# LoRA product with a gate on one Trainium2 core: weight loads spread over 128 partitions, setup work moved, GpSimd subtractions halved

## Chip, cores and metric

The kernel runs on one core of one Trainium2 chip. The metric is the device time of one execution in microseconds (us), lower is better. Three runs of the kernel before took 1516.53, 1519.27 and 1520.31 us, median 1519.27 us.

## The reference

`x` is 8 x 512 x 2048 (item, row, column), float32. Each item b picks one of 16 matrices of 2048 x 2048 by an index, multiplies, and adds the residual. A second part takes a mean over the first `length` columns of every row, filters these means along the rows with five taps, and multiplies by one plus a sigmoid.

```python
def l0(x, adapter_ids, weight):
    w = weight[adapter_ids]
    return jnp.einsum('bsi,boi->bso', x, w)

def l1(x, length, conv_w):
    mask = (jnp.arange(T)[None, :] < length[:, None])
    y = jnp.einsum('bet,bt->be', x, mask) / length[:, None]
    yc = conv1d(y, conv_w, padding=2)
    return x * sigmoid(yc)[:, :, None]

x = x + l0(x, ids, weight)
x = x + l1(x, lengths, conv_w)
```

## The kernel before, in words

The work is written by hand, one instruction stream for each engine, with semaphores between them. It goes in 16 steps n: item b = n // 2, and within it pair p = n % 2 of output chunks (a chunk is 512 of the 2048 output columns). A step handles two chunks c = 0 and 1 with a Strassen-like scheme: 22 units of work (table ORDER), some plain ("C", c, w), some products ("P", r, v) of sums and differences of blocks. Float32 operands are split into a high and a low part and TensorE multiplies high by high, low by high and high by low.

**Loads.** Weights and x lie in memory with the contraction along the row, so they must be turned. They come in pieces of 1 MB: z = 0 to 3 of a chunk, 128 rows of the matrix each. A piece goes to one of three buffers `raw`, on whose partition 32q + b and place c lies the part q (512 columns, 2 KB) of row 32c + b. SP issues four DMAs of 256 KB for a piece (L234), one for each q. So each of them writes 32 partitions, q's quarter of the buffer, with four runs of 2 KB on each. There are 32 pieces of x and 128 of weights, 640 DMAs. SP issues them in the order of `pieces`, and before a piece it waits until the piece three before it has been turned (semaphore `turned`, L232). Behind the weights of chunk 1 and after three pieces of the next chunk, it issues the residual, x itself in its natural layout, two DMAs of 1 MB for each pair, 128 partitions each (L247). The results are stored by ACT's queue, also 1 MB each.

**VectorE (DVE)** turns each piece with two 32 x 32 block transposes (L328), of which `wblk` and `wcl` (or `xs` for x) come. `turn_chunk(n, 1)` may begin when GpSimd has made the low part of unit ("C", 0, 3), since `wcl` is used again; `turn_chunk(n + 1, 0)` when it has made that of ("C", 1, 3) of step n, and when the last differences of blocks (L400) are made. The same engine makes the low parts of x (L362, L369), sums of x (L374), the low parts of four units (L395), and adds products from PSUM to the residual (L428). It starts with two setup routines: `prepare_lengths` (18 tiny instructions) and `prepare_band` (9 instructions on 128 x 384), in which every instruction waits for the one before. They wait for the small inputs `len_i` and `taps`; `band` is also made from an iota that GpSimd put into the first columns of `x1`, the buffer into which the residual comes later.

**ScalarE (ACT)** rounds every unit's weights to the high part in a ring of three buffers (L583), and **GpSimd (POOL)** makes the low part, weight minus high part, of 18 of the 22 units (`lo_w` at L757, instruction L760), 128 x 1024 each, 288 in all. **TensorE (PE)** waits for the high part of a unit, multiplies, waits for the low part and multiplies again (L814, L816, L823 for plain units, L850, L852, L858 for products).

The lines on which the load rests:

```python
x_v = x.rearrange("n (z c b) (q i) -> n z q b c i", z=ZS, b=BLK, q=QUADS)
...
                for q in range(QUADS):
                    sp.dma_start(raw[s % RAWS][BLK * q:BLK * (q + 1)],
                                 source[:, q].rearrange("n b c i -> (n b) c i")).then_inc(raw_loaded[s % RAWS], 16)
```

Of the kernel before, what the change touches and what calls it, by code (L numbers as in the profile page):

```python
# [5 lines left out]
ALU = mybir.AluOpType  # L6
ACT = mybir.ActivationFunctionType
AX_X = mybir.AxisListType.X
F32 = mybir.dt.float32
# [5 lines left out]
BLK = 32  # L15
QUADS = P // BLK
ROWS = 512
# [21 lines left out]
RING = 3  # L39
# [22 lines left out]
def lora_gate_program(nc, x, adapter_ids, lengths, weight, conv_w, out):  # L62
# [6 lines left out]
    CHUNKS = OUT_DIM // ROWS  # L69
    ST = S // P  # L70
    PAIRS = CHUNKS // 2
    N = B * PAIRS
    PAIR_COLS = 2 * ROWS
    ZS = 4
    RAWS = 3
    LOAD_INC = 16 * QUADS

    x_v = x.rearrange("n (z c b) (q i) -> n z q b c i", z=ZS, b=BLK, q=QUADS)
    w_v = weight.rearrange("a (m z c b) (q i) -> a m z q b c i", m=CHUNKS, z=ZS, b=BLK, q=QUADS)
    res_v = x.rearrange("n (h t p) (r j) -> n r h p t j", h=2, p=P, r=PAIRS)  # L80
    out_v = out.rearrange("n (h t p) (r j) -> n r h p t j", h=2, p=P, r=PAIRS)

# [50 lines left out]
    with ExitStack() as ctx:  # L133
# [91 lines left out]
        @block.sync  # L225
        def _(sp):
            sp.dma_start(ids[:, :], adapter_ids.rearrange("(a n) -> a n", a=1)).then_inc(ids_loaded, 16)

            def load(name, source):
                s = PIECE[name]  # L230
                if s >= RAWS:
                    sp.wait_ge(turned, 2 * (s - RAWS + 1))  # L232
                for q in range(QUADS):
                    sp.dma_start(raw[s % RAWS][BLK * q:BLK * (q + 1)],  # L234
                                 source[:, q].rearrange("n b c i -> (n b) c i")).then_inc(raw_loaded[s % RAWS], 16)

            def load_x(b, z):
                load(("x", b, z), x_v[bass.ds(b, 1), z])

            def load_w(n, c, z, adapter):  # L240
                load(("w", n, c, z), w_v[bass.ds(adapter, 1), PAIRS * (n % PAIRS) + c, z])

            def load_residual(b, p):
                for h in (1, 0):
                    if b > 0:
                        sp.wait_ge(stored[p][h], b * 16)
                    sp.dma_start(x1[:, 2 * h:2 * h + 2, p * PAIR_COLS:(p + 1) * PAIR_COLS],  # L247
                                 res_v[bass.ds(b, 1), p, h].rearrange("n p t j -> (n p) t j")
                                 ).then_inc(residual_loaded[p][h], 16)

            def adapter_of(b):
                return sp.value_load(ids[0:1, b:b + 1], min_val=0, max_val=ADAPTERS - 1)

            load_x(0, 0)
            sp.wait_ge(ids_loaded, 16)
            adapter = adapter_of(0)
            load_w(0, 0, 0, adapter)
            for z in range(1, ZS):
                load_x(0, z)
                load_w(0, 0, z, adapter)  # L260
            for n in range(N):
                b, p = n // PAIRS, n % PAIRS
                for z in range(ZS):
                    load_w(n, 1, z, adapter)
                if p == 0:
                    load_residual(b, 0)
                if p == PAIRS - 1 and n + 1 < N:
                    for z in range(ZS):
                        load_x(b + 1, z)
                    adapter = adapter_of(b + 1)  # L270
                if n + 1 < N:
                    for z in range(RAWS):
                        load_w(n + 1, 0, z, adapter)
                if p == 0:
                    load_residual(b, 1)
                if n + 1 < N:
                    for z in range(RAWS, ZS):
                        load_w(n + 1, 0, z, adapter)
            for p in range(PAIRS):
                for h in range(2):  # L280
                    sp.wait_ge(stored[p][h], B * 16)

        @block.vector
        def _(dve):
# [29 lines left out]
            def prepare_band():  # L314
                term = junk[:, 0:3, :].bitcast(F32)
                distance = x1[:, 0, 0:3 * P].rearrange("p (n m) -> p n m", n=3)
                dve.wait_ge(iota_ready, 2)
                chain(nc.vector.tensor_scalar(band[:, :, :], distance, 0.0, taps[:, 0:1],
                                              ALU.is_equal, ALU.mult))
                for j in range(1, TAPS):  # L320
                    chain(nc.vector.tensor_scalar(term, distance, float(j), taps[:, j:j + 1],
                                                  ALU.is_equal, ALU.mult))
                    chain(nc.vector.tensor_tensor(band[:, :, :], band[:, :, :], term, ALU.add))
# [170 lines left out]
                    masked_sums(b, range(2, ST), "b21")  # L494
                    row_means(b)

            prepare_lengths()
            prepare_band()
            for z in range(ZS):
                turn_x(0, z)  # L500
                turn_w(0, 0, z)
            for u in range(4):
                lo_plain_x(0, u)
            make_s1(0)

            for n in range(N):
                b, p = n // PAIRS, n % PAIRS
# [240 lines left out]
        def _(pool):  # L748
# [8 lines left out]
            def lo_w(n, u):  # L757
                g = unit(n, u)
                pool.wait_ge(hi_ready, g + 1)
                nc.gpsimd.tensor_tensor(ring_lo[:, g % RING, :], unit_source(u),  # L760
                                        ring_hi[:, g % RING, :].bitcast(F32), ALU.subtract).then_inc(lo_pool, 1)

            def lo_x(b, r, source):
                hi, lo = AREA[r]
# [167 lines left out]
```

## Time and profile before

| | us |
|---|---|
| median of three runs | 1519.27 |
| the profiled execution, its own time | 1520.14 |
| its span, first to last instruction | 1518.3 |
| TensorE busy with matmuls | 1356.5 (89%) |
| VectorE busy | 1117.4 (74%) |
| GpSimd busy | 833.0 (55%) |
| ScalarE busy | 590.1 (39%) |

The profile is of one execution. Busy time of an engine is a sum over its instructions. The DMA engines (16 for the core) have a share of busy time of their own, and the profile counts their packets, one for each contiguous run, and one of 4 bytes for each engine that reports its part of a transfer as done. The granted clock of TensorE was 0.968 of full speed over the span. What the profile calls landing is the time from the issue of a DMA to its completion, with the time in which it stands behind others.

### The profile page before, as it was taken

What the parts mean: (1) busy time and instruction counts of PE and PEld (TensorE: products, weight loads), DVE (VectorE), ACT (ScalarE), POOL (GpSimd) and SP (SyncE); (2) the same over time, 40 slices, a digit from 0 to 9 for tenths busy, and PEclk for the clock granted to TensorE, in tenths of its full rate; (3) what the DMA queues carried; (4) which work ended last, traced back from release to release, by engine and by line L of the source; (5) the groups of instructions that cost most, each with busy time, mean ns of one, the idle gap of its engine ahead of it and who ended that gap; (6) DMA issues with size and microseconds to landing.
All of it is one profiled execution on the core that took longest, in us unless ns stands there. A gap on an engine that the chain in (4) does not pass through costs nothing.

```text
span 1518.3 us, 16297 instructions
## 1 busy us (share of the span) xinstructions
PE 1356.5 (89%) x5808; PEld 1106.4 (73%) x5808; DVE 1117.4 (74%) x859; ACT 590.1 (39%) x714; POOL 833.0 (55%) x320
## 2 busy tenths in 40 slices
PE   0779998899989998899997999889988999989995
PEld 0658876788777887678876888668876788767884
DVE  5984877858887598866888578884877858887552
ACT  0433325433344343433344333443334533354333
POOL 0746456564647456563764647646456554647461
PEclk9989999899999999999999999999999999999998
DMA  9575576756855866848569566685586666865602
GB/s 203 118 205 111 111 168 179 208 126 131 176 178 166 181 131 133 238 126 189 112 139 249 138 140 138 169 240 119 122 176 179 189 138 131 175 183 151 139 1 111
DMA packets 109939, 235.97 MB, mean 155 GB/s; under 512 B 11554, under 2 KB 11554, under 8 KB 109858
## 3 DMA queue, kind: packets, MB, share of 16 engines
q1 hardware_dynamic: 100866, 201.37, 58.4%
q10 hardware_dynamic: 8992, 33.56, 5.9%
q8 instruction: 46, 0.75, 0.2%
q14 instruction: 35, 0.29, 0.1%
HBM read 201.33 MB, written 33.55 MB: 155 GB/s over the span
## 4 chain that ended last, share of the span: by engine, by line
PE 45%; DVE 23%; DMA 12%; issue 9%; POOL 6%; SPq 2%; ACT 1%; DVEq 1%; ACTq 0%
PE psum L814 8%; PE psum L823 8%; PE psum L816 8%; PE psum L858 7%; PE psum L852 7%; PE psum L850 7%; DMA raw<-weight 7%; POOL ring_lo L760 6%; DVE wblk L400 4%; DVE x L428 3%; DMA raw<-x 3%; DVE ring_lo L395 3%; DVE xs L374 2%; DVE wcl L328 2%; SPq L234 2%
## 5 line engine op out<-in xcount | busy, mean ns | idle before, releaser
L760 POOL TENSOR_TENSOR ring_lo<-wcl,ring_hi 128x1024 fp32r<-128x1024 f32 x128 | 334.0, 2622 | 493.8 <-ACT ring_hi L583 493.8
L760 POOL TENSOR_TENSOR ring_lo<-wblk,ring_hi 128x1024 fp32r<-128x1024 f32 x160 | 433.5, 2719 | 163.9 <-ACT ring_hi L583 163.9
L814 PE MATMUL psum<-ring_hi,xc_hi 128*128 128x512 f32 x1024 | 409.7, 400 | 81.8 <-DVE xc_lo L362 46.2
L583 ACT CAST ring_hi<-wblk 128x1024 fp32r<-128x1024 f32 x224 | 235.5, 1054 | 521.3 <-PE psum L823 239.4
L816 PE MATMUL psum<-ring_hi,xc_lo 128*128 128x512 f32 x1024 | 407.1, 398 | 0.0
L850 PE MATMUL psum<-ring_hi,xs 128*128 128x512 f32 x896 | 355.4, 397 | 0.0
L852 PE MATMUL psum<-ring_hi,xs 128*128 128x512 f32 x896 | 354.6, 396 | 0.0
L328 DVE STREAM_TRANSPOSE wblk<-raw 128x1024 f32<-128x1024 f32 x128 | 156.4, 1222 | 211.1 <-DMA raw<-weight 125.8
L858 PE MATMUL psum<-ring_lo,xs 128*128 128x512 f32 x896 | 248.3, 400 | 49.9 <-DVE ring_lo L395 47.2
L814 PEld LDWEIGHTS psum<-ring_hi,xc_hi 128*128 128x128 f32 x1024 | 197.2, 193 | 130.2 <-ACT ring_hi L583 46.9
L428 DVE TENSOR_TENSOR x<-psum,x 128x1024 f32<-128x1024 f32 x144 | 173.6, 1214 | 134.3 <-PE psum L858 117.6
L823 PE MATMUL psum<-ring_lo,xc_hi 128*128 128x512 f32 x1024 | 258.1, 391 | 0.0
L858 PEld LDWEIGHTS psum<-ring_lo,xs 128*128 128x128 f32 x896 | 170.3, 192 | 92.9 <-DVE ring_lo L395 51.9
L400 DVE TENSOR_TENSOR wblk<-wblk 128x1024 f32<-128x1024 f32 x128 | 224.6, 1773 | 10.4 <-POOL ring_lo L760 6.5
L816 PEld LDWEIGHTS psum<-ring_hi,xc_lo 128*128 128x128 f32 x1024 | 197.3, 193 | 41.2
L583 ACT CAST ring_hi<-wcl 128x1024 fp32r<-128x1024 f32 x128 | 133.1, 1051 | 238.1 <-DVE wcl L328 121.5
L823 PEld LDWEIGHTS psum<-ring_lo,xc_hi 128*128 128x128 f32 x1024 | 193.5, 189 | 40.5
L850 PEld LDWEIGHTS psum<-ring_hi,xs 128*128 128x128 f32 x896 | 172.6, 193 | 36.8
L852 PEld LDWEIGHTS psum<-ring_hi,xs 128*128 128x128 f32 x896 | 172.4, 192 | 36.7
L328 DVE STREAM_TRANSPOSE wcl<-raw 128x1024 f32<-128x1024 f32 x128 | 153.8, 1202 | 0.0
L374 DVE TENSOR_TENSOR xs<-xs 128x1024 f32<-128x1024 f32 x32 | 92.2, 2883 | 0.5
L639 ACT ACTIVATE junk<-x 128x512 bf16<-128x512 f32 x96 | 60.4, 629 | 66.2 <-DVE x L428 63.2
(44 smaller groups left out, 625.0 us busy)
## 6 DMA issues: line engine op xcount, KB each, us to landing
raw<-weight SPq DMA_DIRECT2D x512, 256.0 KB, 8.3
raw<-x SPq DMA_DIRECT2D x128, 256.0 KB, 8.3
x<-x SPq DMA_DIRECT2D x32, 1024.0 KB, 6.5
out<-x ACTq DMA_DIRECT2D x32, 1024.0 KB, 4.3
ids<-adapter_ids SPq DMA_DIRECT2D x1, 0.0 KB
len_i<-lengths ACTq DMA_DIRECT2D x1, 4.0 KB, 2.6
taps<-conv_w ACTq DMA_DIRECT2D x1, 2.5 KB, 4.4
```

The costliest lines, as they stand in the source:

```text
L328: nc.vector.transpose(to.rearrange("p t (c b) -> p t c b", b=BLK), raw[s % RAWS][:, :, g * HALF:(g + 1) * HALF].rearrange("p c (t i) -> p ...
L374: nc.vector.tensor_tensor(area32(to), area32(a), area32(c), op).then_inc(s_made, 1)
L400: nc.vector.tensor_tensor(wblk_half(to, v), wblk_half(a, v), wblk_half(c, v), ALU.subtract).then_inc(t_made, 1)
L428: nc.vector.tensor_tensor(part_of, psum[:, acc], part_of, ALU.add).then_inc(acc_read, 1)
L583: nc.scalar.copy(ring_hi[:, g % RING, :], unit_source(u)).then_inc(hi_ready, 1)
L760: nc.gpsimd.tensor_tensor(ring_lo[:, g % RING, :], unit_source(u), ring_hi[:, g % RING, :].bitcast(F32), ALU.subtract).then_inc(lo_pool, 1)
L814: nc.tensor.matmul(acc, xc_hi[:, 2 * w + k, rows], hi, start=first(t) and k == 0, stop=False, skip_group_check=True)
L816: nc.tensor.matmul(acc, xc_lo[:, 2 * w + k, rows], hi, start=False, stop=False, skip_group_check=True)
L823: mm = nc.tensor.matmul(acc, xc_hi[:, 2 * w + k, rows], ring_lo[:, g % RING, k * ROWS:(k + 1) * ROWS], start=False, stop=last and k == 1, ...
L850: nc.tensor.matmul(psum[:, acc, h, :], xs[:, hi, 2 * v + j, rows], w_hi, start=first and v == 0 and j == 0, stop=False, skip_group_check=True)
L852: nc.tensor.matmul(psum[:, acc, h, :], xs[:, lo, 2 * v + j, rows], w_hi, start=False, stop=False, skip_group_check=True)
L858: mm = nc.tensor.matmul(psum[:, acc, h, :], xs[:, hi, 2 * v + j, rows], ring_lo[:, g % RING, j * ROWS:(j + 1) * ROWS], start=False, stop=v ...
```

## The change

The four DMAs of a piece are cut another way: one for each c. Each writes one run of 2 KB on all 128 partitions. In memory its source is the 32 rows 32c to 32c + 31 whole; it is walked with the part q outermost, then the row b, then the 512 columns, since partition 32q + b takes part q of row b. The bytes, their places in `raw`, the size of a DMA (256 KB) and their number are as before. `prepare_lengths` and `prepare_band` stand behind the first turns and `make_s1(0)`. `lo_w` on GpSimd makes each low part in two instructions of 512 columns, of which the second signals.

```diff
-    LOAD_INC = 16 * QUADS
-
-    x_v = x.rearrange("n (z c b) (q i) -> n z q b c i", z=ZS, b=BLK, q=QUADS)
-    w_v = weight.rearrange("a (m z c b) (q i) -> a m z q b c i", m=CHUNKS, z=ZS, b=BLK, q=QUADS)
+    LOAD_INC = 16 * ZS
+
+    x_v = x.rearrange("n (z c b) (q i) -> n z c q b i", z=ZS, b=BLK, q=QUADS)
+    w_v = weight.rearrange("a (m z c b) (q i) -> a m z c q b i", m=CHUNKS, z=ZS, b=BLK, q=QUADS)
...
-                for q in range(QUADS):
-                    sp.dma_start(raw[s % RAWS][BLK * q:BLK * (q + 1)],
-                                 source[:, q].rearrange("n b c i -> (n b) c i")).then_inc(raw_loaded[s % RAWS], 16)
+                for c in range(ZS):
+                    sp.dma_start(raw[s % RAWS][:, c, :],
+                                 source[c]).then_inc(raw_loaded[s % RAWS], 16)
 
             def load_x(b, z):
-                load(("x", b, z), x_v[bass.ds(b, 1), z])
+                load(("x", b, z), [x_v[bass.ds(b, 1), z, c].rearrange("n q b i -> (n q) b i") for c in range(ZS)])
 
             def load_w(n, c, z, adapter):
-                load(("w", n, c, z), w_v[bass.ds(adapter, 1), PAIRS * (n % PAIRS) + c, z])
+                load(("w", n, c, z), [w_v[bass.ds(adapter, 1), PAIRS * (n % PAIRS) + c, z, e].rearrange(
+                    "n q b i -> (n q) b i") for e in range(ZS)])
...
-            prepare_lengths()
-            prepare_band()
             for z in range(ZS):
                 turn_x(0, z)
                 turn_w(0, 0, z)
             for u in range(4):
                 lo_plain_x(0, u)
             make_s1(0)
+            prepare_lengths()
+            prepare_band()
...
-                nc.gpsimd.tensor_tensor(ring_lo[:, g % RING, :], unit_source(u),
-                                        ring_hi[:, g % RING, :].bitcast(F32), ALU.subtract).then_inc(lo_pool, 1)
+                for k in range(2):
+                    half = slice(k * ROWS, (k + 1) * ROWS)
+                    last = nc.gpsimd.tensor_tensor(ring_lo[:, g % RING, half], unit_source(u)[:, half],
+                                                   ring_hi[:, g % RING, half].bitcast(F32), ALU.subtract)
+                last.then_inc(lo_pool, 1)
```

The order of SP's queue is the same; the shape with which a load writes its buffer is not (partitions x runs x elements). The first rows of SP's queue before:

```order
L227 DMA ids<-adapter_ids 1x8
L234 DMA raw<-x 32x4x512 x4
L252 TENSOR_LOAD ids [waits ids_loaded]
L252 ISA x2
L234 ISA
L234 DMA raw<-weight 32x4x512
```

and after the change:

```order
L227 DMA ids<-adapter_ids 1x8
L234 DMA raw<-x 128x1x512 x4
L253 TENSOR_LOAD ids [waits ids_loaded]
L253 ISA x2
L234 ISA
L234 DMA raw<-weight 128x1x512
```

Each load now writes 128 partitions, in the same place of the queue; the rows show the written side only, the read side is in the diff.

VectorE at the program's start, before (the setup routines end with the rows on `band`):

```order
L312 COPY weigh<-len_inv 128x8 [waits setup_steps]
L318 TENSOR_SCALAR band<-x,taps 128x384 [waits iota_ready,setup_steps]
L321 TENSOR_SCALAR junk<-x,taps 128x384 [waits setup_steps]
L323 TENSOR_TENSOR band<-band,junk 128x384 [waits setup_steps]
...
L328 STREAM_TRANSPOSE xs<-raw 128x8x128 [waits raw_loaded0,setup_steps]
```

and after:

```order
L329 STREAM_TRANSPOSE wblk<-raw 128x8x128 [waits raw_loaded1]
L329 STREAM_TRANSPOSE wcl<-raw 128x8x128 [waits raw_loaded1]
L363 TENSOR_TENSOR xc_lo<-xs,xc_hi 128x1024 [waits x_hi_ready] x4
L375 TENSOR_TENSOR xs<-xs 128x1024 [waits turned]
L295 MEMSET mean 128x6 [waits consts_loaded]
...
L324 TENSOR_TENSOR band<-band,junk 128x384 [waits setup_steps]
L375 TENSOR_TENSOR xs<-xs 128x1024 [waits setup_steps]
L375 TENSOR_TENSOR xs<-xs 128x1024 [waits s_made] x2
L329 STREAM_TRANSPOSE wblk<-raw 128x8x128 [waits raw_loaded2,lo_pool]
```

The 27 setup instructions moved from ahead of the first turn to between the first of the four sums of x (L374 before, L375 now) and the other three.

## Rows read from the trace of the kernel before

**Rows 1.** The page: busy time of the engines, and the span in 40 slices.

```profile
PE 1356.5 (89%) x5808; PEld 1106.4 (73%) x5808; DVE 1117.4 (74%) x859; ACT 590.1 (39%) x714; POOL 833.0 (55%) x320
DMA  9575576756855866848569566685586666865602
```

**Rows 2.** The page: the chain that ended last; then the waits of the whole span.

```profile
PE 45%; DVE 23%; DMA 12%; issue 9%; POOL 6%; SPq 2%; ACT 1%; DVEq 1%; ACTq 0%
...
DVE wblk L328 <- DMA raw<-weight: 125.8, 34, 7.2
```

**Rows 3.** The page: DMA packets, queues (q1 is SP's, q10 ACT's), issues and landing.

```profile
DMA packets 109939, 235.97 MB, mean 155 GB/s; under 512 B 11554, under 2 KB 11554, under 8 KB 109858
...
q1 hardware_dynamic: 100866, 201.37, 58.4%
q10 hardware_dynamic: 8992, 33.56, 5.9%
...
raw<-weight SPq DMA_DIRECT2D x512, 256.0 KB, 8.3
raw<-x SPq DMA_DIRECT2D x128, 256.0 KB, 8.3
x<-x SPq DMA_DIRECT2D x32, 1024.0 KB, 6.5
out<-x ACTq DMA_DIRECT2D x32, 1024.0 KB, 4.3
```

**Rows 4.** DMA rates in 40 slices of 0 to 46 us, and SP's queue there.

```profile
GB/s 0 9 111 246 239 221 221 224 216 221 219 228 208 228 144 134 264 212 221 224 224 223 226 224 228 212 230 217 228 224 228 212 232 216 228 221 232 210 240 205
...
q1 hardware_dynamic: 5195, 9.47, 98.0%
```

**Rows 5.** DMA rates in 40 slices of 80 to 100 us: two residual loads, then weights.

```profile
GB/s 426 410 426 393 410 418 389 254 209 209 217 217 246 229 221 221 217 242 225 217 213 234 229 234 217 213 242 225 221 217 225 234 229 225 229 250 266 279 369 401
```

**Rows 6.** Stretches: length, busy of PE, PEld, DVE, ACT, POOL, clock, DMA share, GB/s.

```profile
0.00:46.20 46.20, 0.00 (x0) 0.02 (x1) 27.17 (x44) 3.53 (x4) 1.41 (x9) 1.00 0.98 206
...
120.00:140.00 20.00, 20.00 (x90) 16.57 (x89) 10.26 (x9) 4.22 (x4) 11.40 (x5) 1.00 0.45 98
```

**Rows 7.** Timeline of VectorE, first items: start, length, instruction, idle before it.

```profile
5.61 0.06 DVE L294 MEMSET mean<- 128x6 f32 x1 [5.61 <-DMA taps<-conv_w]
...
13.84 2.37 DVE L328 STREAM_TRANSPOSE xs<-raw 128x1024 f32<-128x1024 f32 x2
...
63.00 6.65 DVE L374 TENSOR_TENSOR xs<-xs 128x1024 f32<-128x1024 f32 x2
...
80.69 1.20 DVE L328 STREAM_TRANSPOSE wcl<-raw 128x1024 f32<-128x1024 f32 x1
...
127.57 1.23 DVE L328 STREAM_TRANSPOSE wblk<-raw 128x1024 f32<-128x1024 f32 x1
...
138.91 1.20 DVE L328 STREAM_TRANSPOSE wcl<-raw 128x1024 f32<-128x1024 f32 x1
...
151.82 1.25 DVE L328 STREAM_TRANSPOSE wblk<-raw 128x1024 f32<-128x1024 f32 x1 [7.84 <-POOL ring_lo L760]
```

**Rows 8.** Timeline of VectorE: the last piece of the program is turned.

```profile
1436.75 1.25 DVE L328 STREAM_TRANSPOSE wblk<-raw 128x1024 f32<-128x1024 f32 x1 [3.76 <-DMA raw<-weight]
```

**Rows 9.** Groups of instructions, GpSimd: busy us, mean ns of one, idle before.

```profile
L760 POOL TENSOR_TENSOR ring_lo<-wblk,ring_hi 128x1024 fp32r<-128x1024 f32 x160 | 433.5, 2719 | 163.9 <-ACT ring_hi L583 163.9
L760 POOL TENSOR_TENSOR ring_lo<-wcl,ring_hi 128x1024 fp32r<-128x1024 f32 x128 | 334.0, 2622 | 493.8 <-ACT ring_hi L583 493.8
...
L751 POOL IOTA x<- 128x128 f32 x3 | 0.6, 238 | 0.4 <-POOLq L925 0.4
L754 POOL IOTA column<- 128x512 f32 x1 | 0.6, 560 | 0.0
```

## The prediction

> **What bounds it now.** I read the busy times first [rows 1]: TensorE has matmuls for 1356.5 of 1518.3 us, so 162 us are its gaps, and 46.2 of these are the start, in which it does nothing [rows 6]. The chain of waits [rows 2] gives DMA 12% of the path; the listed wait of VectorE for weights is 125.8 us in 34 waits. So loads are the second limit, and in the first 46 us they are the only one: SP's queue has its engines busy for 98.0% of that stretch [rows 4]. The rates say how. While pieces load, the slices stand near 221 GB/s with engines full [rows 4]. While the residual loads, at the beginning of [rows 5], they stand at 390 to 426 GB/s, on the same 16 engines and the same queue. The two differ in run length (2 KB against 4 KB) and in the partitions written (32 against 128). Over the whole span loads leave slack: the DMA row of [rows 1] is mostly at 5 to 8 tenths.
>
> **The loads.** A transfer's engines have to be read from its completion packets. [rows 3] show 11554 packets under 512 B. SP issues 672 transfers of 32 or 128 rows and ACT 34 of 128 rows; at 16 completion packets each these give 706 x 16 = 11296. ACT's two small inputs add 2 x 128 = 256 data packets, the one-row load of the indices adds its data packet, and 1 is left for its completion: 11554. So 16 engines share a transfer whose outer count is 32 or 128, and one engine takes a transfer of one row. How the work is divided hangs on the outer count. In the changed kernel the written side has 128, but the read side is walked as 4 parts x 32 rows x 512 columns, and parts (512 columns apart) and rows (2048 apart) can't be merged to 128. Its outer count is 4. I take it that the division follows the smaller of both, and that each load runs on 4 of the 16 engines, the same 4 each time, since nothing in the instruction names others. The trace of before has no transfer with two different outer counts, so it bears this out in part only.
>
> The Trainium skill, DMA: Bandwidth & Descriptors, section Why a DMA increments its semaphore by 16 and not by 1, has this as a rule: the number of engines is the largest up to 16 that divides the slowest count above one of both sides, and on the queues of SP and ACT they are the lowest-numbered ones. The packet count above agrees with it; by it these loads have 4 engines, and the sum below holds.
>
> The price of that. Loads move 640 x 256 KB = 167.8 MB, so 41.9 MB on each of the four engines. The rate of one engine has two nearest rows. ACT's queue moved 33.56 MB in 5.9% of 16 x 1518.3 us [rows 3], 23.4 GB/s for each engine, in runs of 4 KB; the best slice of [rows 5] gives 426 / 16 = 26.6. Loads as they are now give 221 / 16 = 13.8 [rows 4]. I take 23.4: the low rate goes with 16 engines that write to 32 partitions at once, and four engines on 128 partitions press far less on what they write to. Then:
> - Loads: 41.9 MB / 23.4 GB/s = 1792 us, 11.2 us for a piece of 1 MB.
> - Residuals and stores, 67.1 MB over 16 engines, take 4.19 MB / 23.4 = 179 us of the same four engines. Together 1971 us, more than the present span.
> - Pauses of these engines. With three buffers, they stop when three pieces wait to be turned. Between the last turn of a step's chunk 1 (81.9 us) and the first of the next chunk (127.6) lie 45.7 us [rows 7], in which TensorE works through the units between (it is busy for 20 of 20 us there [rows 6]). Three pieces and two residual transfers fill 3 x 11.2 + 2 x 2.8 = 39.2 us; the turn (2.4) and the first bytes of the fourth (2, an estimate from the first slices of [rows 4]) bring the stretch to 50.1. So 10.9 us of pause, once for each of 8 items, 87 us. In the other step of an item, four pieces of x lie in between, and no pause is left. Between chunk 0 and chunk 1 (140.1 to 151.8, 11.7 us [rows 7]) one piece fills it.
> - Start: 3 us to the first bytes [rows 4]. End: from the turn of the last piece to the end 1518.3 - 1436.7 = 81.6 us [rows 8], in which 11 us of stores lie that are counted above: 71.
>
> Sum 1971 + 87 + 3 + 71 = 2132 us, and 1.8 us outside the span (1520.14 against 1518.3): 2134, against the profiled execution's 1520.14; the median of the runs is 0.9 us below that. I say 2130. In this sum TensorE, VectorE and ScalarE lie under the loads: their 1356.5, 1117 and 590 us fit.
>
> With 26.6 GB/s: 1577 + 158, pauses of 15 us, 120 in all, 74 for both ends: about 1930. With 13.8: 3040 + 179 + 76, no pauses: about 3295.
>
> **The setup** is 8.2 us of VectorE (5.6 to 13.8 us [rows 7]). At the start nothing is gained by taking it out: the first weights are then not landed, with pieces of 11 us. In its new place it delays three sums of x and then the turn of chunk 1, which began at 69.6 us. In the forecast the pieces of chunk 1 need 45 us from the last turn of chunk 0, while VectorE's work in between (low parts, sums, setup) takes about 33: hidden, 0 us. Without that cover (16 engines) it costs up to 8 us there. Bounds -8 and +8.
>
> **The GpSimd halves.** 288 instructions become 576 [rows 9]. No row has a 512-column subtraction. The iotas give 238 ns for 128 columns and 560 for 512: 0.84 ns a column and 131 ns fixed. So 288 x 0.13 = 38 us more of GpSimd, which is 55% busy; if an extra instruction costs a whole small iota's 560 ns, 161 us. On the path of before GpSimd had 6%, 91 us or 34 instructions: 4.5 us, at most 19. Shorter holds could also let VectorE in earlier, so a few us of gain are not excluded. Under the loads I take 0.
>
> **The rivals.**
> - *All 16 engines are used, and it becomes faster.* For it: the residual's 390 to 426 GB/s with 128 partitions written [rows 5] against 221, so the written side clearly matters; against it: the read side's count of 4. A piece then takes 2.6 us instead of 4.7. The start is bound by VectorE's turns, 8 x 2.4 us behind a first landing near 6: TensorE begins near 27 instead of 46, 19 us gained. Of the 125.8 us of waits some 3 us for each of the 34 could go, but only what shows in TensorE's gaps counts, some 25 us. Less 8 for the setup and 5 for GpSimd: about 1490, range 1440 to 1515. It decides if more than about six engines share a load: 167.8 MB at 6 x 23.4 GB/s is 1195 us, with residuals 1374.
> The Trainium skill, SBUF — State Buffer, section Door 1, says that partitions p and p + 32 share a port and that 32 partitions reach 8 of 16. The trace agrees with its half rate, 221 against some 410. It speaks for this rival.
> - *Four engines, but they press on each other.* The four quarters are walked in step, as the 16 engines now meet in one quarter, and a rate nearer to 13.8 stays: 16 GB/s gives 2621 + 179 + 76 = 2876, 13.8 gives 3295. For it: the half rate of now; against it: only a quarter of the engines.
> - *The engines are as before and nothing is gained*: the rate is bound by 2 KB runs, not by partitions, and setup and GpSimd cost 5 to 20 us: 1520 to 1540. The 2 KB rate has no other row, so it can't be excluded.
>
> **How the numbers follow.** Forecast (four engines at 20 to 26.6 GB/s, 1930 to 2450): 0.6. Four engines slower than that: 0.26. Sixteen engines, faster: 0.11. As before: 0.03, of which I give 0.01 to within 0.3% (about what a measurement can tell from no change). Faster 0.11, same 0.01, slower 0.88. The range from 1930 to 2900 takes in the forecast and most of the slower rate, and leaves out both cases with 16 engines and the slowest end, together near 0.2.
>
> **What would show it.** Packets under 512 B fall by 640 x 12 to 3874. The DMA row of the 40 slices stands at 2 to 3 tenths, with rates at or below 107 GB/s wherever no residual or store runs. VectorE's waits for `raw` grow to several hundred us, TensorE's busy share falls to about 64%, its first matmul comes near 95 us. Landing of a load grows to 20 to 35 us. If instead 11554 small packets stay and pieces run at 350 GB/s or more, the engine count was my error; with 3874 packets and a per-engine rate near 14, only the size.

## The result, and the profile after

| | median us | lowest to highest | ratio to the kernel before, 95% interval |
|---|---|---|---|
| before (four runs beside it) | 1519.41 | 1516.53 to 1520.31 | |
| changed | 1978.44 | 1977.56 to 1979.05 (four runs) | 1.3025, 1.3002 to 1.3047 |

The change makes the kernel 459 us slower. The profiled execution took 1979.05 us, its span is 1977.3 us.

The page of the changed kernel: busy times, the DMA rows of its 40 slices, packets, queues, the shares of the chain, three groups of instructions and two groups of DMA issues.

```profile
PE 1422.7 (72%) x5808; PEld 1150.8 (58%) x5808; DVE 1065.6 (54%) x859; ACT 590.2 (30%) x714; POOL 945.6 (48%) x608
...
DMA  2233222442234322353224422244223442234312
GB/s 94 102 101 111 103 102 102 162 152 103 102 118 161 136 103 102 135 173 107 102 102 161 157 99 102 102 161 154 103 102 118 161 136 103 102 135 165 116 38 85
DMA packets 102261, 235.96 MB, mean 119 GB/s; under 512 B 3874, under 2 KB 3874, under 8 KB 102178
...
q1 hardware_dynamic: 93186, 201.34, 28.3%
q10 hardware_dynamic: 8992, 33.56, 4.2%
...
SPq 28%; DMA 21%; POOL 17%; DVE 16%; PE 9%; issue 7%; ACT 1%; DVEq 1%; ACTq 0%
...
L763 POOL TENSOR_TENSOR ring_lo<-wcl,ring_hi 128x512 fp32r<-128x512 f32 x256 | 378.6, 1508 | 820.0 <-ACT ring_hi L584 820.0
...
L763 POOL TENSOR_TENSOR ring_lo<-wblk,ring_hi 128x512 fp32r<-128x512 f32 x320 | 499.8, 1589 | 184.1 <-ACT ring_hi L584 183.9
L329 DVE STREAM_TRANSPOSE wblk<-raw 128x1024 f32<-128x1024 f32 x128 | 158.2, 1236 | 594.2 <-DMA raw<-weight 486.0
...
x<-x SPq DMA_DIRECT2D x32, 1024.0 KB, 16.3
out<-x ACTq DMA_DIRECT2D x32, 1024.0 KB, 7.9
```

Beside [rows 1] the DMA row falls from mostly 5 to 8 tenths to 2 to 4, and TensorE's share from 89% to 72%. Beside [rows 3] the packets under 512 B fall from 11554 to 3874: 7680 fewer, 12 for each of the 640 loads. Only 4 engines now report a load as done. Beside [rows 2] the chain has lost most of TensorE and is led by SP's queue and DMA, 49% together, and VectorE's wait for weights has grown from 125.8 to 486.0 us. TensorE's busy time itself rose by 66 us with the same instructions, since the clock granted to it was 0.869 over the span instead of 0.968.

DMA in the changed kernel from 0 to 100 us: rates of 40 slices, and SP's queue with its share of 16 engines.

```profile
GB/s 1 60 90 102 102 102 102 102 102 102 102 102 102 102 102 103 102 102 102 102 102 102 102 102 102 102 103 102 102 102 102 102 102 105 102 102 102 103 102 102
...
q1 hardware_dynamic: 4946, 9.82, 25.5%
```

A busy share of a quarter at a rate that does not move, 102 GB/s: four engines full, twelve idle, and 102 / 4 = 25.6 GB/s for each. The same stretch of [rows 4] shows 98.0% and 221 GB/s.

The instructions of SP's queue that issue the loads, minimum/median/maximum in ns, and the queue's timeline at the start (start, length, instruction).

```profile
L234 SPq DMA_DIRECT2D raw<-weight x512: 548/2311/6195, 5.2 to 1884.1; - x171
L234 SPq DMA_DIRECT2D raw<-x x128: 528/2445/4091, 1.2 to 1689.3; - x128
```

```profile
1.15 2.73 SPq L234 DMA_DIRECT2D raw<-x  x4
5.23 9.29 SPq L234 DMA_DIRECT2D raw<-weight  x4
```

An issue took a median of 317 ns (weights) and 432 ns (x) before. Now the first four take 2.73 us together, and from then on an issue lasts about as long as its transfer: four take 9.3 us, and 4 x 2.31 to 2.45 is 9.2 to 9.8. This is why the page gives SPq 28% of the chain. Read with the rates, SP doesn't run slowly; it seems to stand in its own instruction until the four engines take more. Behind this backlog the residual lands in 16.3 us instead of 6.5 [rows 3]. The page lists no landing time for the loads; it lists none for e2_walk8 below either, where an issue lasts 0.62 us, so that says nothing of the backlog.

VectorE's timeline: the first pieces, the fourth piece of chunk 1, the first and the fourth of the next chunk, and the last piece of the program.

```profile
25.70 1.25 DVE L329 STREAM_TRANSPOSE wblk<-raw 128x1024 f32<-128x1024 f32 x1 [7.89 <-DMA raw<-weight]
...
35.97 2.37 DVE L329 STREAM_TRANSPOSE xs<-raw 128x1024 f32<-128x1024 f32 x2 [7.89 <-DMA raw<-x]
...
46.23 1.25 DVE L329 STREAM_TRANSPOSE wblk<-raw 128x1024 f32<-128x1024 f32 x1 [7.89 <-DMA raw<-weight]
...
144.37 1.25 DVE L329 STREAM_TRANSPOSE wblk<-raw 128x1024 f32<-128x1024 f32 x1 [11.46 <-DMA raw<-weight]
145.54 1.20 DVE L329 STREAM_TRANSPOSE wcl<-raw 128x1024 f32<-128x1024 f32 x1
...
191.44 1.25 DVE L329 STREAM_TRANSPOSE wblk<-raw 128x1024 f32<-128x1024 f32 x1 [0.69 <-POOL ring_lo L763]
...
207.01 1.25 DVE L329 STREAM_TRANSPOSE wblk<-raw 128x1024 f32<-128x1024 f32 x1 [8.69 <-DMA raw<-weight]
...
1897.77 1.25 DVE L329 STREAM_TRANSPOSE wblk<-raw 128x1024 f32<-128x1024 f32 x1 [7.94 <-DMA raw<-weight]
```

A piece every 10.26 us, where [rows 7] turns one as soon as the setup allows and the rates of [rows 4] bring one each 4.7 us. Even after the long gap between the chunks, in which three pieces wait ready, the fourth is late by 8.7 us: it can't be loaded before the first of the three buffers has been turned.

Stretches of the changed kernel: length, busy time of PE, PEld, DVE, ACT and POOL, clock, DMA share, GB/s.

```profile
120.00:124.00 4.00, 0.11 (x1) 0.00 (x0) 3.79 (x7) 0.00 (x0) 0.00 (x0) 1.00 0.00 0
128.00:132.00 4.00, 2.72 (x7) 1.61 (x5) 4.00 (x5) 0.00 (x0) 0.00 (x0) 0.50 0.14 40
...
134.20:142.60 8.40, 0.00 (x0) 0.00 (x0) 0.00 (x0) 0.00 (x0) 0.00 (x0) 0.50 0.99 256
...
145.00:165.00 20.00, 14.84 (x53) 12.01 (x54) 18.95 (x17) 7.78 (x11) 7.00 (x4) 0.72 0.26 102
...
175.00:190.00 15.00, 15.00 (x67) 12.40 (x67) 5.06 (x3) 4.69 (x5) 15.00 (x11) 1.00 0.50 142
```

TensorE stops near 120 us, at a clock still of 1.00, and has little work until about 150. From 128 us on the clock is 0.50, the lower of its two levels (1.2 and 2.4 GHz), and it comes back only after TensorE has work again, so that it averages 0.72 from 145 to 165. Where TensorE had work without a gap, it is 1.00. Loads that are too slow cost twice, in the gaps and in slower matmuls, but in this kernel both lie in the time that the loads take anyway.

### The profile page after: what moved, and what is told of

Same layout as the page of the kernel before. It is cut to its first block, busy times and chain, and to the rows that moved or that the text cites. A ratio compares the mean times of both kernels' runs of the same rounds, so it can differ in the third digit from the quotient of the medians.

```text
span 1977.3 us, 16584 instructions
## 1 busy us (share of the span) xinstructions
PE 1422.7 (72%) x5808; PEld 1150.8 (58%) x5808; DVE 1065.6 (54%) x859; ACT 590.2 (30%) x714; POOL 945.6 (48%) x608
## 2 busy tenths in 40 slices
DMA packets 102261, 235.96 MB, mean 119 GB/s; under 512 B 3874, under 2 KB 3874, under 8 KB 102178
## 4 chain that ended last, share of the span: by engine, by line
SPq 28%; DMA 21%; POOL 17%; DVE 16%; PE 9%; issue 7%; ACT 1%; DVEq 1%; ACTq 0%
SPq L234 28%; DMA raw<-weight 17%; POOL ring_lo L763 17%; DMA raw<-x 3%; PE psum L862 3%; DVE wcl L329 3%; PE psum L854 2%; PE psum L856 2%; DVE xs L375 2%; DVE x L429 2%; DVE junk L476 2%; DVE wblk L329 1%; DVE wblk L401 1%; DVE xs L329 1%; DVE ring_lo L396 1%
## 5 line engine op out<-in xcount | busy, mean ns | idle before, releaser
L763 POOL TENSOR_TENSOR ring_lo<-wcl,ring_hi 128x512 fp32r<-128x512 f32 x256 | 378.6, 1508 | 820.0 <-ACT ring_hi L584 820.0
L818 PE MATMUL psum<-ring_hi,xc_hi 128*128 128x512 f32 x1024 | 422.7, 413 | 247.4 <-DVE x L429 156.4
L763 POOL TENSOR_TENSOR ring_lo<-wblk,ring_hi 128x512 fp32r<-128x512 f32 x320 | 499.8, 1589 | 184.1 <-ACT ring_hi L584 183.9
L329 DVE STREAM_TRANSPOSE wblk<-raw 128x1024 f32<-128x1024 f32 x128 | 158.2, 1236 | 594.2 <-DMA raw<-weight 486.0
L862 PE MATMUL psum<-ring_lo,xs 128*128 128x512 f32 x896 | 262.1, 417 | 223.4 <-DVE ring_lo L396 216.4
L854 PE MATMUL psum<-ring_hi,xs 128*128 128x512 f32 x896 | 374.9, 418 | 61.9 <-ACT ring_hi L584 61.9
L820 PE MATMUL psum<-ring_hi,xc_lo 128*128 128x512 f32 x1024 | 418.1, 408 | 0.0
L856 PE MATMUL psum<-ring_hi,xs 128*128 128x512 f32 x896 | 372.2, 415 | 0.0
L854 PEld LDWEIGHTS psum<-ring_hi,xs 128*128 128x128 f32 x896 | 183.4, 205 | 105.8 <-issue 57.9
L401 DVE TENSOR_TENSOR wblk<-wblk 128x1024 f32<-128x1024 f32 x128 | 193.5, 1525 | 36.9 <-POOL ring_lo L763 33.0
L856 PEld LDWEIGHTS psum<-ring_hi,xs 128*128 128x128 f32 x896 | 183.3, 205 | 40.5
L329 DVE STREAM_TRANSPOSE xs<-raw 128x1024 f32<-128x1024 f32 x64 | 75.0, 1216 | 112.8 <-DMA raw<-x 112.8
L590 ACT CAST xc_hi<-xs 128x1024 fp32r<-128x1024 f32 x32 | 33.4, 1044 | 185.2 <-DVE xs L329 185.2
## 6 DMA issues: line engine op xcount, KB each, us to landing
x<-x SPq DMA_DIRECT2D x32, 1024.0 KB, 16.3
```

Source lines behind the costliest of these rows:

```text
L329: nc.vector.transpose(to.rearrange("p t (c b) -> p t c b", b=BLK), raw[s % RAWS][:, :, g * HALF:(g + 1) * HALF].rearrange("p c (t i) -> p ...
L401: nc.vector.tensor_tensor(wblk_half(to, v), wblk_half(a, v), wblk_half(c, v), ALU.subtract).then_inc(t_made, 1)
L763: last = nc.gpsimd.tensor_tensor(ring_lo[:, g % RING, half], unit_source(u)[:, half], ring_hi[:, g % RING, half].bitcast(F32), ALU.subtract)
L818: nc.tensor.matmul(acc, xc_hi[:, 2 * w + k, rows], hi, start=first(t) and k == 0, stop=False, skip_group_check=True)
L820: nc.tensor.matmul(acc, xc_lo[:, 2 * w + k, rows], hi, start=False, stop=False, skip_group_check=True)
L854: nc.tensor.matmul(psum[:, acc, h, :], xs[:, hi, 2 * v + j, rows], w_hi, start=first and v == 0 and j == 0, stop=False, skip_group_check=True)
```

## The experiments

Eleven kernels ran, in three groups, each on one chip beside the kernel before. All ratios are to the kernel before of the same group (medians 1520.84, 1520.44 and 1520.51 us); the intervals are of 95%.

### How many engines share a load

Theory: the number of engines follows the smaller outer count of both sides, here the 4 parts of the read side. Rival: the written side or the run length sets the rate. The two edits leave the written side, the size and the number of the DMAs and change only the order in which the source is walked. The runs then land on other partitions, so these two kernels don't compute the reference; only their times and traces are read.

e1_walk16, outer count 128:

```diff
-    x_v = x.rearrange("n (z c b) (q i) -> n z c q b i", z=ZS, b=BLK, q=QUADS)
+    x_v = x.rearrange("n (z c b) (q i) -> n z c b q i", z=ZS, b=BLK, q=QUADS)
...
-                load(("x", b, z), [x_v[bass.ds(b, 1), z, c].rearrange("n q b i -> (n q) b i") for c in range(ZS)])
+                load(("x", b, z), [x_v[bass.ds(b, 1), z, c].rearrange("n b q i -> (n b q) i") for c in range(ZS)])
```

> The changed kernel, but the read side of each load is walked row by row with the part inside, so its outer count is 128 and not 4. The same bytes are read and 128 partitions written; runs land on other partitions, so the pieces hold the values in another place. Theory (the smaller outer count sets how many engines carry a load): 11554 small packets again, a piece of 1 MB in about 2.6 us where loads alone run (350 GB/s and more), TensorE's first matmul near 27 us, time 1440 to 1515. Rival (writing 128 partitions in runs of 2 KB is slow by itself): still near 102 GB/s and 1978 us.

e2_walk8, outer count 8:

```diff
-    x_v = x.rearrange("n (z c b) (q i) -> n z c q b i", z=ZS, b=BLK, q=QUADS)
+    x_v = x.rearrange("n (z c e r) (q i) -> n z c r q e i", z=ZS, e=16, r=2, q=QUADS)
...
-                load(("x", b, z), [x_v[bass.ds(b, 1), z, c].rearrange("n q b i -> (n q) b i") for c in range(ZS)])
+                load(("x", b, z), [x_v[bass.ds(b, 1), z, c].rearrange("n r q e i -> (n r q) e i") for c in range(ZS)])
```

> The changed kernel, but the read side is walked as 8 x 16 x 512 (same bytes, other places). Theory: 8 engines at the 25.6 GB/s that each of four shows, so 205 GB/s where loads alone run, 3874 + 640 x 4 = 6434 small packets, a piece in 5.1 us, time 1500 to 1570, near the kernel before. Rival: rate and time as in the changed kernel, 102 GB/s and 1978 us.

Measured: e1_walk16 1472.23 us, 0.969 (0.966 to 0.972), with the first matmul at 31.6 us and not near 27. e2_walk8 1553.65 us, 1.022 (1.019 to 1.025). Rates of 0 to 46 us in 40 slices, packets, and SP's queue, of e1_walk16 and then of e2_walk8, with the latter's issues:

```profile
GB/s 0 16 36 223 360 401 394 395 358 406 395 385 371 388 392 381 347 274 331 335 312 283 365 362 388 338 365 403 390 333 301 16 0 0 0 0 0 0 0 0
```

```profile
GB/s 0 2 68 151 159 178 203 199 201 198 208 196 201 208 201 203 205 203 205 203 205 203 205 203 203 203 207 201 205 207 199 205 207 201 203 205 205 203 201 201
...
q1 hardware_dynamic: 4442, 8.57, 49.2%
```

```profile
L234 SPq DMA_DIRECT2D raw<-weight x512: 600/617/4447, 5.2 to 1470.6; - x171
```

With 4, 8 and 16 engines the rate is 102, 204 and some 390 GB/s: 25.6 for each at 4 and 8, about 24 at 16. The packets under 512 B were 3874, 6434 and 11554, which is 640 x 4, 8 and 16 beside the 1314 of the other transfers. That settles the number of engines. The Trainium skill gives this rule (DMA: Bandwidth & Descriptors, section Why a DMA increments its semaphore by 16 and not by 1), and the traces agree with it at all three counts. Nor is it the order of the reads: e2_walk8 still jumps through the rows and has twice the rate of the changed kernel. The 128-partition destination runs near 390 GB/s with the same 2 KB runs that gave 221 before, so the run length was not what held the old loads. e1_walk16 also reads whole rows one after another, which the old loads don't; e7_two_queues below keeps the old order and still gets far above 221, which leaves the 32 partitions written at a time. And with 8 engines on 128 partitions a load is still slightly slower than with 16 engines on 32.

### The three parts of the change, each by itself

e3_loads_only leaves the setup at the start and the low parts whole:

```diff
+            prepare_lengths()
+            prepare_band()
             for z in range(ZS):
...
-            prepare_lengths()
-            prepare_band()
...
-                for k in range(2):
-                    half = slice(k * ROWS, (k + 1) * ROWS)
...
+                nc.gpsimd.tensor_tensor(ring_lo[:, g % RING, :], unit_source(u),
```

> The kernel before with the new loads alone; setup first, GpSimd in one instruction. Theory: the loads are the whole loss, so 1960 to 1985 us, within 1% of the changed kernel. Rival: the halves on GpSimd or the late setup carry part of it, then 1950 or less.

Measured: 1974.71 us, 1.299 (1.295 to 1.303). The loads alone bring 454 of the 459 us. That the other two parts together add only 5 doesn't mean that each does nothing; the traces behind e9_walk16_alone show it.

e4_halves_only is the kernel before with the change's `lo_w`, and nothing else of the change.

> The kernel before with the GpSimd halves alone. The profile of the changed kernel shows 2 x 1508 and 2 x 1589 ns for what took 2622 and 2719, some 0.4 us more for each of 288 low parts, 120 us of GpSimd. Theory: GpSimd is mostly off the path (6% of the chain before), so 4 to 20 us slower, 1523 to 1540. Rival: GpSimd becomes the bound of the stretches in which VectorE waits for it, 30 us or more.

Measured: 1498.15 us, 0.986 (0.984 to 0.988). It is faster by 22.7 us, 1.4% and well clear of the interval, which neither theory had. e5_setup_late is the kernel before with the two setup calls moved behind `make_s1(0)`.

> The kernel before with the setup alone moved behind the first of the sums. Theory (the tiny instructions now run beside GpSimd and each waits for its instruction in hand, as the trace of the 16-engine walk shows: 22.5 us for what took 8.2): the first turn comes up to 5 us earlier but loads bind the start, so TensorE still begins near 46 us, and the turn of chunk 1 begins 15 to 25 us later than at 69.6 us; of this TensorE loses 5 to 15 us, time 1522 to 1535. Rival (the 8.2 us are simply moved and hidden): within 0.3% of before.

Measured: 1533.24 us, 1.009 (1.007 to 1.011), so 13 us slower. VectorE's timeline of e5_setup_late, two rows of `prepare_lengths` and where it ends:

```profile
63.42 2.32 DVE L303 TENSOR_SCALAR len_rel<-len_f 128x8 f32<-128x8 f32 x1
65.77 2.31 DVE L305 TENSOR_TENSOR start_f<-start_f,len_rel 128x8 f32<-128x8 f32 x1
...
70.47 0.17 DVE L305 TENSOR_TENSOR start_f<-start_f,len_rel 128x8 f32<-128x8 f32 x1
...
80.85 1.24 DVE L328 STREAM_TRANSPOSE wblk<-raw 128x1024 f32<-128x1024 f32 x1
```

The same instruction on 8 columns takes 0.17 us once GpSimd is idle and 2.3 us beside its subtractions. So the setup takes 18.5 us there (58.66 to 77.19) instead of 8.2, and the turn of chunk 1 begins at 80.85 instead of 69.57.

e9_walk16_alone is the kernel before with the loads of e1_walk16, and like it leaves the runs on other partitions than the reference needs. It asks whether the parts add up: e1_walk16 without the halves' gain and without the setup's 13 us of loss should be about 1481.

> The kernel before with loads that write 128 partitions and are read row by row, part inside, so on 16 engines; setup first, GpSimd in one instruction. Runs land on other partitions, so the pieces hold the values in another place. It prices what the new loads would bring if all engines carried them. From the parts: the three together on 16 engines took 1472, the halves alone give 22 us and the late setup costs 13, so 1472 + 22 - 13 = 1481 if they add, range 1470 to 1495. Rival: the faster loads are mostly hidden, as only the waits of VectorE for a chunk's fourth piece show, above 1500.

Measured: 1481.47 us, 0.974 (0.972 to 0.977). With loads that are not the bound the three parts add.

In the changed kernel the small two look as if they vanished under the loads, 1978.4 against 1974.7 for the loads alone. The traces show something else. DMA rates from 80 to 240 us in slices of 4 us, of the changed kernel and of e3_loads_only, and the fourth piece of chunk 1 in the latter:

```profile
GB/s 104 102 102 102 102 102 102 106 102 19 0 2 40 151 270 207 105 101 101 101 102 101 106 242 264 123 86 4 12 98 102 101 102 102 102 102 104 102 106 102
```

```profile
GB/s 104 102 102 102 102 102 102 106 99 65 172 257 190 104 101 101 102 102 101 106 224 261 143 95 2 2 75 106 102 102 101 102 101 104 102 106 102 102 102 102
```

```profile
133.01 1.25 DVE L329 STREAM_TRANSPOSE wblk<-raw 128x1024 f32<-128x1024 f32 x1 [11.59 <-DMA raw<-weight]
```

With the late setup the engines that load stand still from 117 to 130 us, some 13 us; in e3_loads_only it is under 2. Three pieces are all that fits into the buffers, and they take 31 us, while VectorE needs 36 from the last turn of chunk 0 (its end, 89.7 us) to the first of chunk 1 (126.04), where e3_loads_only needs 25. So the fourth piece comes at 144.37 instead of 133.01, 11.4 us later. By the last piece of the program the lead of e3_loads_only has shrunk to 3.7 us (1894.11 against 1897.77). The later pauses of the loads, summed from rates in slices of 1 us, are 37 us in the changed kernel and 49 in e3_loads_only. The halves are the only other difference, so they are the likely cause, but no run has the new loads with only one of the two. Two effects of about 12 us cancel here; neither is hidden.

### Why the halves gain

VectorE's subtraction of blocks (L400 in all three) reads two operands from the same memory as GpSimd's. Its rows in the kernel before, in e4_halves_only and in e6_quarters (below), minimum/median/maximum in ns:

```profile
L400 DVE TENSOR_TENSOR wblk<-wblk x128: 1180/1226/3418, 85.4 to 1470.7; 128x1024 f32<-128x1024 f32 x128
```

```profile
L400 DVE TENSOR_TENSOR wblk<-wblk x128: 1180/1226/2318, 79.9 to 1447.4; 128x1024 f32<-128x1024 f32 x128
```

```profile
L400 DVE TENSOR_TENSOR wblk<-wblk x128: 1181/1226/14983, 80.5 to 1489.1; 128x1024 f32<-128x1024 f32 x128
```

One place of the timeline of the kernel before, and the same place in e4_halves_only, the two engines in turn:

```profile
176.66 3.42 DVE L400 TENSOR_TENSOR wblk<-wblk 128x1024 f32<-128x1024 f32 x1
...
176.59 2.39 POOL L760 TENSOR_TENSOR ring_lo<-wcl,ring_hi 128x1024 fp32r<-128x1024 f32 x1 [13.93 <-ACT ring_hi L583]
```

```profile
171.31 2.31 DVE L400 TENSOR_TENSOR wblk<-wblk 128x1024 f32<-128x1024 f32 x1
...
171.25 3.52 POOL L762 TENSOR_TENSOR ring_lo<-wcl,ring_hi 128x512 fp32r<-128x512 f32 x2 [13.78 <-ACT ring_hi L583]
174.73 2.55 POOL L762 TENSOR_TENSOR ring_lo<-wblk,ring_hi 128x512 fp32r<-128x512 f32 x2
```

Before, VectorE stood for the whole of GpSimd's 2.39 us and then ran its own 1.1. With halves it waits for the first half only and ends 1.1 us sooner; GpSimd's second half waits in its place, and the pair takes 3.52 us. In the last row, where VectorE disturbs little, a pair takes 2.55 instead of some 2.4. So the exchange is GpSimd's time, of which this kernel has plenty, for VectorE's, of which it has not: VectorE's busy time fell from 1117.4 to 1054.5 us, GpSimd's rose from 833 to 940. Of TensorE's listed waits, that for the low parts made by VectorE fell from 47.2 to 35.5 us and that for the residual's sum from 35.5 to 27.8: 19.4 of the 23 us of span. The Trainium skill, SBUF — State Buffer, section Who interferes with whom, has the rule that a VectorE instruction with two operands in this memory and a GpSimd instruction that reads it exclude each other for the length of one instruction. Both rows agree with it.

If shorter is better, quarters should gain more. e6_quarters:

```diff
-                for k in range(2):
-                    half = slice(k * ROWS, (k + 1) * ROWS)
+                for k in range(4):
+                    half = slice(k * HALF, (k + 1) * HALF)
```

> The kernel before with each low part on GpSimd in four instructions of 256 columns. Theory (each engine's two-input instruction waits for the one in hand on the other, so a shorter GpSimd instruction frees VectorE sooner): VectorE's block differences fall further from a mean of 1537 ns with halves, towards 1400, VectorE's busy time by some 30 us more; but a low part lasts 3.5 us and more where VectorE is busy, so the time is 1490 to 1510, no clear gain over the halves. Rival (the gain of the halves came from something else, such as an earlier start of the second half): VectorE's means stay at 1537 and the time rises by GpSimd's extra instructions, above 1510.

Measured: 1535.5 us, 1.009 (1.007 to 1.011), a miss. The sums of x (L374) did go on falling, 2883, 2377 and 1702 ns in the mean for whole, halves and quarters. But the block subtraction went 1773, 1537, 2228 ns, with single ones of 15 us. VectorE's and GpSimd's timelines there:

```profile
108.44 16.10 DVE L400 TENSOR_TENSOR wblk<-wblk 128x1024 f32<-128x1024 f32 x2 [3.10 <-POOL ring_lo L762]
...
105.58 11.19 POOL L762 TENSOR_TENSOR ring_lo<-wblk,ring_hi 128x256 fp32r<-128x256 f32 x16
116.72 5.61 POOL L762 TENSOR_TENSOR ring_lo<-wcl,ring_hi 128x256 fp32r<-128x256 f32 x8
```

GpSimd ran some 20 quarters back to back after VectorE's turn had come, and VectorE did not get in between them until GpSimd had to stop. What decides who is let in was not found: at 512 columns the engines alternate, at 256 GpSimd keeps its place in stretches like this one.

e10_all_pool_halves halves GpSimd's 24 low parts of x (`lo_x`) as well, on top of e4_halves_only.

> The kernel before with halves for the weights and also for the 24 low parts of x that GpSimd makes (L766). Theory (VectorE's two-input instructions wait for GpSimd's instruction in hand): the sums of x (L374, mean 2377 ns with halves for weights) and the low parts of x (L369, 1937 ns) fall further, 24 x 1.1 us at most, and some of it shows at each item's start: 1490 to 1498. Rival: nothing, or VectorE is starved for several us as in the run with quarters, 1500 and more.

Measured: 1501.42 us, 0.988 (0.986 to 0.990). L374 fell a little more (2266 ns), but TensorE's wait for VectorE's low parts rose to 41.0 us, and the time is not better than e4's 1498.15, a miss.

### A faster kernel from what was learned

The old loads write 32 partitions at a time, and that held their rate. e7_two_queues takes e4_halves_only and, for the first eight pieces, lets ACT's queue issue parts 2 and 3, so that two parts of the buffer are written at the same time:

```diff
-                for q in range(QUADS):
+                for q in range(2 if s < 2 * ZS else QUADS):
...
+            for s, name in enumerate(pieces[:2 * ZS]):
+                if s >= RAWS:
+                    act.wait_ge(turned, 2 * (s - RAWS + 1))
...
+                for q in (2, 3):
+                    act.dma_start(raw[s % RAWS][BLK * q:BLK * (q + 1)],
+                                  source[:, q].rearrange("n b c i -> (n b) c i")).then_inc(raw_loaded[s % RAWS], 16)
```

> The kernel before with the GpSimd halves, and the first eight pieces loaded from two queues: SP takes the quarters 0 and 1, ACT, which is idle there, the quarters 2 and 3. All transfers keep 32 rows and 16 engines; the computation is whole. Theory (the rate of the loads as before is set by what 32 partitions can take, so two quarters at once run faster): near 350 GB/s in the start, TensorE's first matmul at 31 to 36 us in place of 46, time 1498 less 8 to 14, so 1484 to 1490. Rival (the limit is in the 2 KB runs): 221 GB/s and 1498 as with the halves alone.

Measured: 1492.06 us, 0.982 (0.980 to 0.984), the fastest kernel that computes all of the reference. The start was missed, and the time lies just outside the 1484 to 1490 that were expected. DMA rates of e7_two_queues from 0 to 46 us, then TensorE's wait for its first unit:

```profile
GB/s 0 12 56 176 274 237 214 228 280 347 360 353 185 21 0 66 182 349 237 248 347 321 301 347 342 271 269 281 269 283 255 305 230 219 232 212 233 219 230 221
```

```profile
PE psum L828 <- DVE xc_lo L362: 41.5, 1, 41.5
```

The two queues (q1 is SP's, q10 ACT's) in two stretches, first 5.7 to 6.8 us, then 10.4 to 13.8:

```profile
q10 hardware_dynamic: 131, 0.25, 102.1%
q1 hardware_dynamic: 14, 0.02, 7.2%
```

```profile
q10 hardware_dynamic: 355, 0.64, 57.0%
q1 hardware_dynamic: 315, 0.57, 49.5%
```

The rate reaches 347 to 360 GB/s where both queues move about as much, on the same 16 engines and with the same runs. It is 214 to 237 where one of them has nearly all the packets, as in the first stretch, though both have loads issued. The setup still holds the first turn until 14.2 us, and the queues stand empty near 16 us for want of a buffer. TensorE begins at 41.5 us instead of 46.3 in e4_halves_only, which I had put at 31 to 36.

e8_two_queues_lengths adds to it `prepare_lengths` behind the block differences of step 0, where VectorE had idled; only `prepare_band` stays at the start.

> As the run with two queues, and the 18 tiny instructions of the lengths stand behind the block differences of step 0, where VectorE idled some 10 us, with the band still first. Theory: the first turn 3.6 us earlier, of which 2 to 4 show, 1481 to 1487; beside GpSimd the tiny instructions take 5 to 10 us there, hidden. Rival: they delay the add that TensorE waits for, no gain or up to 10 us lost.

Measured: 1495.52 us, 0.983 (0.981 to 0.985). TensorE began 2.2 us earlier, at 39.3, but the lengths took 13.6 us in their new place (103.23 to 116.79), again beside GpSimd. Nothing is left of the gain, a miss: 1481 to 1487 were expected.

e11_two_queues_all_halves joins e7_two_queues and e10_all_pool_halves.

> Both: the first eight pieces from two queues, and halves for all that GpSimd subtracts. The computation is whole. If the parts add: 6 us less than the run beside it with halves alone on one queue, 1484 to 1492. The first matmul at 42 us or earlier, the start bound by the three setup and load terms.

Measured: 1497.24 us, 0.985 (0.982 to 0.987), no better than e7_two_queues, a miss.

## Why the prediction was right, and where its terms were off

The forecast was 2130 us with a range of 1930 to 2900; it took 1978. The direction and the mechanism were right: four engines carry the loads, and the loads bind the kernel. The total is 155 us too high (2134 against 1979.05), and nearly all of it is the rate of the loads. The other terms were off by up to 50 us each and happen to cancel. Its own steps:

- **Engine count, 4 of 16.** Shown: 3874 small packets as forecast, a DMA share of 25.5%, and the counts of 8 and 16 in e2_walk8 and e1_walk16.
- **Rate of one engine.** Taken as 23.4 GB/s, bounded by 26.6 above; it was 25.6. So the loads were 41.9 MB / 25.6 = 1638 us and not 1792, 154 us less, as much as the whole error. The value of ACT's queue, which I took because it was measured over the whole kernel, came from stores; the upper bound came from loads, the kind of transfer in question, and was within 4%. (With 20 GB/s the prediction's own terms give about 2420 and not 2450 as the end of its first case; nothing hangs on it.)
- **Residuals and stores.** 179 us forecast; 4.19 / 25.6 gives 164. But where a residual runs beside the loads, all 16 engines are full at 256 GB/s (134.20 to 142.60 us above), 16 GB/s for each. From this stretch I estimate 3.1 us lost to the four engines for each of 16 pairs of residuals, 50 us in all, which the forecast did not have.
- **Pauses.** 10.9 us forecast for each item, 87 in all. The stretch that they were worked out from, 45.7 us from the last turn of a chunk to the first of the next, was 191.44 - 146.74 = 44.7. The rates in slices of 1 us show 8 us of pause in the first item and some 4 in each later one, 37 in all. The place was right, the size less than half.
- **Ends.** First matmul at 90.9 us (forecast near 95); last turn to the end 79.5 us (81.6).
- **The setup.** Forecast: hidden under the loads, since the four pieces of chunk 1 need 45 us and VectorE's work in between 33. This step was wrong in mechanism. The fourth piece can't be loaded before the first is turned, so the cover is three pieces, 31 us, and VectorE took 36, because the setup's length was 22.5 us (99.82 to 122.38) and not 8.2. The engines stood still for some 13 us. The bound of 8 took the duration of [rows 7], when GpSimd was idle; in e5_setup_late the move cost 13 us.
- **The sum again.** 2 outside the span, 3 at the start, 1638, 164, 50 (the estimate), 37 and 13 of pauses, and 79.5 less 10 of stores at the end make 1977 of 1979 us. How closely they meet rests on the estimate.
- **The halves.** Fixed part forecast 0.13 us for each instruction added; an undisturbed pair shows 2.55 against 2.4. "Shorter holds could also let VectorE in earlier" stood in the text as not excluded; it was the larger effect, 22.7 us of gain without the new loads. GpSimd's own time rose by 113 us and not 38, since it now waits for VectorE between the halves.
- **TensorE.** Share 72%, forecast about 64%: part is the shorter span, part the 66 us more of matmul time at the lower clock, which the forecast had left out and which lie under the loads.
- **The landing times** of 20 to 35 us can't be compared; the page lists none for the loads. That SP itself would stand in its issues, 28% of the chain, was not forecast. I see no cost of it in the time, since the queue had little else to issue.

The rivals. *Sixteen engines*: forecast 1490 us (1440 to 1515); e1_walk16 gives 1472 when the condition is made true. Its threshold, about six engines, was wrong: with 8 the kernel is still 2.2% slower than before. That fits the old loads, which already moved 221 GB/s, as much as 8.6 engines at 25.6. I had asked when the loads fit under TensorE, and not when they become faster than they were. *Four that press on each other*: fell, 25.6 GB/s each, near the best slice of [rows 5] (426 / 16 = 26.6). *As before*: fell; e1_walk16 and e7_two_queues show that 2 KB runs are not what held the rate.

## What to carry to other kernels

A DMA's rate is set by both sides: before spreading the written side over more partitions, write down the outermost count of the read side too, and compare the engines it leaves, times the rate of one, with the rate that the old form reached. Count the small packets of the profile per DMA: they tell how many engines share a transfer. Before calling work hidden under loads, compare its length with what the free buffers can still take in, not with all the loads to come. Take the length of a VectorE instruction from the stretch into which it is moved, with what GpSimd does there; and where GpSimd has slack and VectorE has not, cutting GpSimd's instructions in two can be worth more than it costs, but try the size, since four pieces lost what two had gained.

## What the hardware showed that I had not expected

- On 4 engines, issuing a DMA of 256 KB held SP for 2.31 us in the median, the time of the transfer; with 8 engines 0.62 us, with 16 0.33 us (e1_walk16).
- Instructions of VectorE on 8 columns took 1.0 to 2.3 us beside GpSimd's subtractions and 0.17 us without, also those with a single operand in this memory (TENSOR_SCALAR, CAST); RECIPROCAL took 0.20 us in both.
- With GpSimd's instructions at 256 columns, VectorE was kept out for up to 14 us at a time (one instruction stood for 15.0 us, of which 1.1 are its own).
- Two queues that write different 32 partitions at the same time reached 360 GB/s on the engines that one queue fills at 221.
- Beside loads that run on four engines, a residual load on all 16 filled them at 256 GB/s, where it ran at 390 to 426 alone.
